# The first feed-forward matrix loaded in the last attention iteration, into buffers shared with attention

**Trace summary.** How to read it: one execution, slowest core, us unless ns; L and a number is a source line. 1 busy time by engine, 2 the same in 40 slices (tenths; PEclk the granted TensorE clock), 3 DMA queues, 4 the chain that set the end, 5 groups by cost and what they waited for, 6 DMA issues and landing times.

```text
span 2826.1 us, 53081 instructions; the slowest of 8 cores (2807.2 to 2826.1 us)
## 1 busy us (share of the span) xinstructions
PE 2057.9 (73%) x17733; PEld 1423.4 (50%) x17733; DVE 1429.6 (51%) x2646; ACT 1154.0 (41%) x2179; POOL 570.1 (20%) x402
## 2 busy tenths in 40 slices
PE   3357645677366775686677574537999999999999
PEld 2135524355153564464455354424776677667765
DVE  1577855778567778778778778611111111111110
ACT  1236525465254565474564465411332232223222
POOL 1112303123031131132132123102211121112100
PEclk8678867678677787787787786668999999999999
DMA  9523394233942323322332220082211121112100
GB/s 193 170 83 113 102 139 139 100 114 119 129 141 90 135 91 112 136 104 84 127 113 99 89 80 12 16 266 88 80 46 45 57 79 45 46 59 77 46 16 31
DMA packets 60308, 269.13 MB, mean 95 GB/s; under 512 B 10097, under 2 KB 10385, under 8 KB 51602
## 3 DMA queue, kind: packets, MB, share of 16 engines
q1 hardware_dynamic: 52978, 241.60, 24.7%
q0 software_dynamic: 7072, 24.13, 6.8%
HBM read 239.52 MB, written 58.72 MB: 106 GB/s over the span
## 4 chain that ended last, share of the span: by engine, by line
PE 54%; DVE 20%; issue 10%; DMA 5%; ACT 5%; another core or an unknown queue 4%; DVEq 1%; ACTq 0%; SPq 0%; POOL 0%; POOLq 0%
PE PB L1584 16%; PE PB L1570 16%; PE PB L275 7%; DVE tmp L677 4%; PE PB L314 4%; DVE Tl L679 3%; DMA W_bf<-wbf_w 2%; DVE Bt L636 2%; PE PB L300 2%; DVE lam L711 1%; PE PB L434 1%; PE PB L418 1%; PE PB L400 1%; PE PB L420 1%
## 5 line engine op out<-in xcount | busy, mean ns | idle before, releaser
L1468 ACT ACTIVATE hfm<-PB,b1c 128x256 bf16<-128x256 f32 x512 | 241.9, 473 | 636.2 <-PE PB L1570 635.7
L1570 PE MATMUL PB<-lnTB,W_bf 128*128 128x256 bf16 x4096 | 459.0, 274 | 42.0 <-ACT hfm L1468 41.0
L1570 PEld LDWEIGHTS PB<-lnTB,W_bf 128*128 128x128 bf16 x4096 | 401.4, 98 | 93.5 <-issue 42.5
L1584 PE MATMUL PB<-W_bf,hfm 128*128 128x512 bf16 x2048 | 444.6, 379 | 0.0
L1200 POOL TENSOR_TENSOR Kt<-k,E 128x1024 bf16<-128x1024 bf16 x64 | 135.2, 2113 | 1101.0 <-ACT E L1001 1042.0
L1584 PEld LDWEIGHTS PB<-W_bf,hfm 128*128 128x128 bf16 x2048 | 200.4, 98 | 238.2
L1515 DVE TENSOR_TENSOR xB<-PB,xB 128x512 f32<-128x512 f32 x64 | 44.2, 691 | 504.3 <-PE PB L1584 504.3
L275 PE MATMUL PB<-lnT,WA 128*128 128x256 bf16 x1024 | 169.1, 337 | 77.1 <-ACT W L1116 73.3
L1523 POOL TENSOR_TENSOR xB<-xB,xR 128x1024 f32<-128x1024 f32 x32 | 75.0, 2364 | 700.6 <-DMA xR<-x 700.6
L500 PE MATMUL PB<-WB,y 128*128 128x512 bf16 x512 | 152.1, 470 | 82.5 <-DVE y L809 82.5
L679 DVE TENSOR_TENSOR Tl<-Tl,tmp 128x31 f32<-128x31 f32 (+15 forms) x496 | 170.1, 343 | 54.2 <-DVE tmp L677 3.6
(11 more groups left out here) (153 smaller groups left out, 3550.3 us busy)
## 6 DMA issues: line engine op xcount, KB each, us to landing
WA<-wbf_Wq SPq DMA_DIRECT2D x15, 2048.0 KB, 8.3
WA<-wbf_Wv SPq DMA_DIRECT2D x15, 2048.0 KB, 8.0
WB<-wbf_Wo SPq DMA_DIRECT2D x14, 2048.0 KB, 9.6
WB<-wbf_Wk SPq DMA_DIRECT2D x13, 2048.0 KB, 8.5
xs<-x SPq DMA_DIRECT2D x16, 1024.0 KB, 6.1
x2scratch<-W SPq DMA_DIRECT2D x64, 256.0 KB, 2.1
wbf_w<-w POOLq DMA_DIRECT2D x2, 8192.0 KB, 85.3
xB<-x2scratch SPq DMA_DIRECT2D x16, 1024.0 KB, 4.8
```

What stands on the lines that cost most here:

```text
L1468: e.activation(hfm[:, hs * MACRO:(hs + 1) * MACRO], PS[UPB[i % 3]][:, 0:MACRO], AF.Relu, bias=b1c[:, hs:hs + 1]).then_inc(s_h, 1)
L1570: t = e.matmul(PS[UPB[i % 3]][:, 0:MACRO], W1[:, kk * FFN + hs * 128:kk * FFN + (hs + 1) * 128], lnTB[m % 2][:, kk * MACRO:(kk + 1) * MACR ...
L1584: t = e.matmul(PS[DNB[i]][:], hfm[:, hs * MACRO + s * 128:hs * MACRO + (s + 1) * 128], W2[:, hs * D + j * 512:hs * D + (j + 1) * 512], sta ...
```

**Starting point.**

| what | value |
|---|---|
| time, median of 3 runs | 2827.47 us (2826.26 to 2829.99) |
| the profiled execution, its own time | 2827.71 us |
| its span, slowest core (core 2) | 2826.1 us |
| spans of the 8 cores | 2807.2 to 2826.1 us |
| PE busy | 2057.9 us, 73% of the span |
| DVE / ACT / POOL busy | 1429.6 / 1154.0 / 570.1 us |
| moved by DMA | 269.13 MB, mean 95 GB/s |
| L1570, matmuls of the hidden slices | 459.0 us busy, 42.0 idle before them, 41.0 of it until ACT hfm L1468 |
| L1584, matmuls of the output | 444.6 us busy, 0.0 idle before them |
| chain that ended last, by engine | PE 54%, DVE 20%, issue 10%, DMA 5%, ACT 5% |
| chain, DMA W_bf<-wbf_w | 2% of the span |

**Task.**

```python
h = layernorm(x)
q, k, v = silu(h @ Wq), silu(h @ Wk), silu(h @ Wv)      # 8 heads of 128
# per head and token, a gated delta rule (a state S of 128 x 128):
#   S = exp(g) * S + a (b S) + k v ;  o = q S
y = rmsnorm(o * sigmoid(h @ Wog1 @ Wog2)) * norm_w
x = x + y @ Wo
h = relu(layernorm(x) @ w1 + b1)                        # 1024 -> 4096
out = x + h @ w2 + b2                                   # 4096 -> 1024
```

**Change tried.** Four tensors W1q of 16 KB per partition take the place of W1 (one quarter of its columns each) and live through both stages. In attention they serve as WA, xs, lnT, q, k, v, ksq, Kt and one of the two buffers of Bt and of qd. At the start of iteration 15 SyncE issues four transfers of 2 MB for W1, each behind waits for the last reader of what lies in its quarter. The feed-forward stage loads only W2 ahead of the second block's rows, and its first block waits for one semaphore per quarter.

```diff
--- before.py
+++ after.py
@@ -81,6 +81,9 @@
 
         PS = [ctx.enter_context(nc.psum_tensor(f"PB{i}", [128, 512], F32)) for i in range(8)]
         ident = sb(ctx, "ident", [128, 128], BF16)
+
+        W1q = [sb(ctx, f"W1_bf{i}", [128, 8 * D], BF16) for i in range(4)]
+        e_w1 = [sem(f"e_w1_{i}") for i in range(4)]
         IDB = ident[:]
 
         def psb(i):
@@ -134,7 +137,7 @@
             "g_set", "g_dec", "g_s0b", "g_v", "g_t", "g_mul"))
 
         with ExitStack() as ca:
-            WA = sb(ca, "WA", [128, 8 * D], BF16)
+            WA = W1q[0]
             WB = sb(ca, "WB", [128, 8 * D], BF16)
             Wf1 = sb(ca, "Wf1_bf", [128, 8 * HD], BF16)
             Wf2 = sb(ca, "Wf2_bf", [128, D], BF16)
@@ -149,22 +152,22 @@
             nw = sb(ca, "nw", [128, 8])
             epsc = sb(ca, "epsc", [128, 4])
             zcol = sb(ca, "zcol", [128, 1])
-            xs = sb(ca, "xs", [128, 2 * D])
+            xs = W1q[2][:, 0:4096].bitcast(F32)
             cNf = sb(ca, "cNf", [128, 1024])
-            lnT = sb(ca, "lnT", [128, 8 * MACRO], BF16)
+            lnT = W1q[1][:, 0:2048]
             lncol = sb(ca, "lncol", [128, 32])
-            q = sb(ca, "q", [128, 2048], BF16)
-            k = sb(ca, "k", [128, 2048], BF16)
-            v = sb(ca, "v", [128, 2048], BF16)
+            q = W1q[1][:, 2048:4096]
+            k = W1q[1][:, 4096:6144]
+            v = W1q[1][:, 6144:8192]
             y = sb(ca, "y", [128, 2048], BF16)
-            ksq = sb(ca, "ksq", [128, 2048], BF16)
+            ksq = W1q[3][:, 6144:8192]
             foh = [sb(ca, f"foh{i}", [128, 512], BF16) for i in range(2)]
             lam = sb(ca, "lam", [128, U * (C + 1)])
             NE = 2
             E = [sb(ca, f"E{i}", [128, 8 * (C + 1)]) for i in range(NE)]
-            Bt = [sb(ca, f"Bt{i}", [128, U * 128], BF16) for i in range(2)]
-            Kt = sb(ca, "Kt", [128, U * 128], BF16)
-            qd = [sb(ca, f"qd{i}", [128, U * C], BF16) for i in range(2)]
+            Bt = [W1q[3][:, 0:4096], sb(ca, "Bt1", [128, U * 128], BF16)]
+            Kt = W1q[2][:, 4096:8192]
+            qd = [W1q[3][:, 4096:6144], sb(ca, "qd1", [128, U * C], BF16)]
             Mx = sb(ca, "Mx", [128, 2048])
             Aq = sb(ca, "Aq", [128, U * C], BF16)
             Ktm = sb(ca, "Ktm", [128, U * 128], BF16)
@@ -1301,6 +1304,31 @@
                         e.dma_start(Vh[1::2, (2 * s + c) * 1024:(2 * s + c + 1) * 1024],
                                     v[c * C:(c + 1) * C, s * D:(s + 1) * D]).then_inc(d_vh, 16)
 
+            def sp_w1(e):
+
+
+                l = NMA - 1
+                e.wait_ge(d_ffn, 32)
+                for p in range(4):
+                    if p == 0:
+                        keys = (("be", l),)
+                    elif p == 1:
+                        keys = (("f2", l, 3),)
+                        e.wait_ge(d_vh, 64 * NMA)
+                        e.wait_ge(v_mul, 8 * NMA)
+                        e.wait_ge(g_mul, 4 * NMA)
+                    elif p == 2:
+                        keys = tuple((nm, l, hp) for nm in ("Kt", "Aq") for hp in range(4))
+                        e.wait_ge(v_xn, 2 * NMA)
+                    else:
+                        keys = (("ss", l), ("R", l - 1, 1, 3), ("O", l - 1, 1, 1))
+                    for key in keys:
+                        b, n = USE[key]
+                        e.wait_ge(bank_full[b], n)
+                    e.dma_start(W1q[p][:].rearrange("p (k j) -> p k j", k=8),
+                                wbf["w1"].ap()[:, p * 1024:(p + 1) * 1024].rearrange("(k p) j -> p k j", p=128)
+                                ).then_inc(e_w1[p], 16)
+
             def sync_a(e):
                 sp_x(e, 0)
                 for dst, src in ((ident, c_ident), (mask, c_mask), (rowsum, c_rowsum),
@@ -1334,6 +1362,8 @@
                 for it in range(-1, NMA):
                     m, n, d = it, it + 1, it + 2
                     vm, vn, vd = valid(m), valid(n), valid(d)
+                    if m == NMA - 1:
+                        sp_w1(e)
                     if vd:
                         b, f = USE["q", d, 3]
                         e.wait_ge(bank_full[b], f)
@@ -1373,7 +1403,6 @@
                 blk.sync(sync_a)
 
         with ExitStack() as cb:
-            W1 = sb(cb, "W1_bf", [128, 8 * FFN], BF16)
             W2 = sb(cb, "W2_bf", [128, 32 * D], BF16)
             b1s = sb(cb, "b1s", [32, 128])
             b2s = sb(cb, "b2s", [1, 1024])
@@ -1420,20 +1449,12 @@
                 e.dma_start(ident32[:], c_ident32.ap()).then_inc(e_c, 16)
                 e.dma_start(b1s[:], wh["b1"].ap().rearrange("(a b) -> a b", a=32)).then_inc(e_b, 16)
                 e.dma_start(b2s[:], wh["b2"].ap()[None, :]).then_inc(e_b, 16)
-                e.wait_ge(d_ffn, 32)
-
-                for i in range(64):
-                    if i >= 8:
-                        e.wait_ge(e_w[i % 8], 16 * (i // 8))
-                    if i < 32:
-                        p, kk = i // 8, i % 8
-                        e.dma_start(W1[:, kk * FFN + p * 1024:kk * FFN + (p + 1) * 1024],
-                                    wbf["w1"].ap()[kk * 128:(kk + 1) * 128,
-                                                   p * 1024:(p + 1) * 1024]).then_inc(e_w[i % 8], 16)
-                    else:
-                        kk = i - 32
-                        e.dma_start(W2[:, kk * D:(kk + 1) * D],
-                                    wbf["w2"].ap()[kk * 128:(kk + 1) * 128, :]).then_inc(e_w[i % 8], 16)
+
+                for kk in range(32):
+                    if kk >= 8:
+                        e.wait_ge(e_w[kk % 8], 16 * (kk // 8))
+                    e.dma_start(W2[:, kk * D:(kk + 1) * D],
+                                wbf["w2"].ap()[kk * 128:(kk + 1) * 128, :]).then_inc(e_w[kk % 8], 16)
                 sp_xb(e, 1)
                 for m in range(NM):
                     if m + 2 < NM:
@@ -1564,11 +1585,11 @@
                             pe_ltb(e, m + 1, 0 if hs == 20 else 1)
                         if i >= 3:
                             e.wait_ge(s_h, i - 2)
+                        if m == 0 and hs % 8 == 0:
+                            e.wait_ge(e_w1[hs // 8], 16)
                         for kk in range(8):
-                            if m == 0 and hs % 8 == 0:
-                                e.wait_ge(e_w[kk], 16 * (hs // 8 + 1))
                             t = e.matmul(PS[UPB[i % 3]][:, 0:MACRO],
-                                         W1[:, kk * FFN + hs * 128:kk * FFN + (hs + 1) * 128],
+                                         W1q[hs // 8][:, kk * D + hs % 8 * 128:kk * D + (hs % 8 + 1) * 128],
                                          lnTB[m % 2][:, kk * MACRO:(kk + 1) * MACRO],
                                          start=(kk == 0), stop=(kk == 7))
                         t.then_inc(q_h, 1)
@@ -1580,7 +1601,7 @@
                             if i == 0:
                                 e.wait_ge(s_h, 32 * m + hs + 1)
                                 if m == 0:
-                                    e.wait_ge(e_w[hs % 8], 16 * (4 + hs // 8 + 1))
+                                    e.wait_ge(e_w[hs % 8], 16 * (hs // 8 + 1))
                             t = e.matmul(PS[DNB[i]][:], hfm[:, hs * MACRO + s * 128:hs * MACRO + (s + 1) * 128],
                                          W2[:, hs * D + j * 512:hs * D + (j + 1) * 512],
                                          start=(hs == 0), stop=(hs == 31))
```

**Estimate beforehand.** TensorE was taken as the steady-state limit, and the order of transfers on SyncE's queue as the limit at the seam. 2827.5 - 25.4 + about 0.5 = 2802.6 us; likeliest 2802.5 us, range 2796 to 2809.

**Effect.** Change in run time: -1.0%.

| | before | after |
|---|---|---|
| median | 2828.6 us (10 runs) | 2798.55 us (9 runs) |
| ratio to before | | 0.990, 95% interval 0.9886 to 0.9914 |
| span of the profiled execution, slowest core | 2826.1 us | 2798.7 us |
| spans of the 8 cores | 2807.2 to 2826.1 us | 2782.7 to 2798.7 us |
| mean span of the 8 cores, over the executions whose cores are on record | 2818.6 us (11, run beside the experiments) | 2789.1 us (9) |

The account below looks back on a forecast made before the run.

Parts of the forecast that it names:

- The stall and its form: At the seam, ScalarE stops at its ninth hidden slice for second-block statistics; TensorE's idle shrinks from 41 to about 16 us.
- the restart behind the stall: TensorE's restart at the seam, at 1926.18, comes near 1901, earlier by W2's loading stretch of 25.35 us.
- the 9.73 us that the prediction kept: Second block's x rows at the seam: their 9.73 us and all behind them keep their length.
- the stage's first hidden slice: Feed-forward start at 1872.8 hangs on the first block's rows, layernorm and transposes, not a matrix; the change leaves it alone.
- W2 complete before its first use: In the feed-forward stage, W2 is fully loaded before its first use; no separate size given.
- a clock no worse: TensorE's clock should be no worse after the change, its idle shrinking from 41 to about 16 us.
- The price of the early load: 8 MB sent in the last attention iteration: about 0.5 us added, up to 3 us allowed for disturbance.
- the way to a slower kernel: The 8 MB hold up the last attention iteration's chain for their whole 27 us, giving 2829 us; slower by over 0.2%: 0.02.

**Why the prediction was right.**

The forecast was 24.9 us less and 2802.5 us; the change saved 28.3 us by the ratio (24 to 32) and took 2798.55 us. The seam is here the stretch from the first request of the feed-forward stage to VectorE's first output sum of that stage.

**Main cause, shown.** The gain comes from the place of the second block's rows in SyncE's queue: behind 32 matrix loads instead of 64. With 8 MB of loads that no compute engine waits for put back in that place, and W1 still loaded early, the kernel took as long as before (ratio 1.0005, interval 0.9988 to 1.0021) and TensorE idled 41.35 us again. In the kernel before, with those rows moved behind the first 8 loads and W1 loaded as late as ever, the ratio was 0.9882 (0.9861 to 0.9903), no less than the whole change brings. SyncE issues in order and held each matrix load to the landing of the one eight before it, so a request behind 64 of them was not even issued until 58.7 us after the stage's first request (1847.92 to 1906.58 us). The Trainium skill's page "DMA: Bandwidth & Descriptors" states, in the section "Anatomy of one DMA — SWDGE (gpsimd) path", that DMA engines do not wait on semaphores and that any such wait is served on the issuing sequencer before dispatch. The trace agrees: the request for x2 rows appears at 1906.58 us, right behind the last of the waiting loads.

**The stall and its form held.** The prediction said that ScalarE waits ahead of its ninth slice for the statistics of the second block, and TensorE then for ScalarE. TensorE stops after 88 matmuls (11 slices: eight read, three banks full) before and after; the idle time went from 41.0 to 15.9 us, where about 16 was forecast.

**The sum: 25.4 us was forecast for the restart behind the stall, and two errors in it cancelled.** On the slowest cores the restart came 78.3 us after the stage's first request before (1926.18 - 1847.92) and 52.9 us after it now (1898.75 - 1845.83), 25.3 us less. The prediction took away W2's own 25.35 us of loading and held all else fixed. But the wait for the second rows' request shrank by 27.8 us, from 58.7 to 30.9 us (1876.72 - 1845.83): with one group of loads gone, the 1.6 us between the two groups (1879.55 to 1881.18) went too, the group that stayed took 27.1 us where W1's took 28.9, and it began 1.0 us later. Against that, the x rows took 12.05 us from issue to landing instead of the 9.73 us that the prediction kept. Over all 8 cores the second rows were asked for 27.7 us earlier (56.8 to 29.1 us after the stage's first request), the x rows took 1.0 us longer (11.2 to 12.2 us), and the seam shortened by 26.7 us, from 106.3 to 79.6. That the forecast term met the slowest cores to 0.1 us is luck; the path was right.

**Between the seam's 26.7 us and the times** lies the scatter of the attention stage. The slowest core reached the feed-forward stage at 1847.92 us before and at 1845.83 us after, while the mean of the 8 cores was 1837.9 and 1840.1, the other way. Over more executions the mean span of the 8 cores fell by 29.5 us (2818.6 to 2789.1 us, 11 and 9 executions), and single executions lie up to 5.7 us from their kernel's mean. No run gives the change a part in this.

**What did not move.** The prediction said that the stage's first hidden slice waits for the first block's own rows and not for a matrix. The first such matmul begins within 0.3 us of the end of VectorE's second copy of the transposed rows in both kernels (1872.57 to 1872.82 us before, 1871.51 to 1871.76 us after), 24.9 and 25.9 us after the first request. The trace of before names a W_bf load as what ended the last 1.05 us of that wait, but the wait is the same 1.05 us with W1 loaded early. Nor did the matrix slow what follows: 88 matmuls ran in 12.38 us before, in 11.10 us after, and in 12.64 us with W1 early and the 8 MB put back, so the difference is not W1's absence. The prediction also expected W2 complete before its first use, and a clock no worse. The last load of W2 was issued at 1876.7 us and its first use came at 1919.5 us, without a wait; the granted clock was 0.833 before and 0.835 after (means of the 8 cores). The rest behind the first output sum is 871.9 us in both.

**The price of the early load was forecast at 0.5 us, with 27 us as the way to a slower kernel.** It is not seen: 28 us at a DMA share of 0.92 and 292 GB/s leave the last iteration at 65.2 us against 65.4 (means of 8 cores). In the other kernels that were run it is 65.5 and 65.7 us with the early load and 65.3 us without. The kernel with the early load and the 8 MB put back does all the seam's transfers of the kernel before, and its ratio bounds the price of the early load and the shared buffers together at -3 to 6 us (1.0005, interval 0.9988 to 1.0021).

**What the prediction did not go on to say** is that early loading and the order are two cures for two limits in a row. With only the order changed (the rows behind 8 loads, W1 late), TensorE's next limit is the end of the matrix loads: the first output tile waited for W2 chunk by chunk from 1912 us on. With early W1 alone, which is the change, the rows still stand behind W2 and cost 15.9 us. With both, the kernel took 2785.22 us (ratio 0.9834, interval 0.9811 to 0.9856) and the seam 63.0 us: once the order is right, the early load saves 6.7 us of the seam (69.6 to 63.0), and 1.4 us in the stretch behind it (873.4 to 872.0).

**What to carry to other kernels.**

When a matmul engine idles beside a long row of loads, follow the chain to the transfer that ended the wait before blaming the bytes: here it was a 1 MB request behind 64 throttled ones in one in-order queue, and one call moved up in the code gave what a rearrangement of 64 KB of on-chip memory per partition gave. Put requests into the queue in the order in which their consumers stall, not in the order of the stages' code. A load moved into an earlier stretch with DMA at 7% cost nothing that was measured here, and with the order put right, so that the bytes themselves were the limit, it was worth 6.7 us of the seam.

**What the runs showed of the hardware.**

All 8 cores load at the seam at about the same time. From a core's first matrix load to its request for the second rows it moved 309 to 339 GB/s before and 314 to 358 GB/s after. The early load in four transfers of 2 MB moved 297 to 334 GB/s in its first 26 us, by core, no faster than the 256 KB transfers with eight under way. The Trainium skill's page "DMA: Bandwidth & Descriptors" puts the HBM side at about 358 GB/s per core (section "Where 436 GB/s comes from"). The whole stretches of loading agree, with 358 GB/s the highest. A shorter stretch goes above it: the slowest core before moved 398 GB/s from 1907 to 1917 us, when the other seven had already asked for their second rows (at 1884.6 to 1901.7 us).

A transfer takes longer beside others: on the slowest cores the x rows of the second block (1 MB), asked for right behind the matrix loads and the x2 rows, took 9.73 us before and 12.05 us after, and those of the third block, asked for when the loads were over, 4.8 and 5.0 us.
